# A DLRM tower with bilinear interactions: plain fp32 matmuls of 64 rows in two row halves, in place of split fp32r matmuls of 128 rows

## The edit

The kernel is rebuilt. The embeddings and the matrices stay plain fp32: no parts, no copies of them by DMA, no folds. A pair of fields (2m, 2m+1) fills the 128 partitions after one transpose, 64 each. A bilinear event (a "block") is two matmuls of 64 rows and 128 output columns, one from the lower and one from the upper 64 partitions, into two PSUM banks, and one multiply of both banks by the pair q. There are 120 blocks and 8 "inner" events (the pairs of fields within two pairs) for each chunk. Chunks have 256, 512, 512, 512 and 256 samples. Selection comes in batches of 8 matmuls of 512 columns, 31 batches for each chunk. The weights of the dense layers stay in SBUF; the matrices (no longer stored twice) are loaded straight to their place. GpSimd still makes 512 gathers of 128 rows each, in a ring of six pairs. PSUM still holds three tiles.

```diff
-NB = 256
-NCH = B // NB
-XR, PR, UR, ER, SR, WR = 3, 6, 4, 4, 2, 2
-LAG = 5
+CHUNKS = [(0, 256), (256, 512), (768, 512), (1280, 512), (1792, 256)]
+XR, PR, SLOTS, RR = 3, 8, 20, 6
+def event_plan():
+    events, col = [], 0
+    for q in range(1, NP):
+        for m in range(q):
+            events.append(Event("block", m, q, col))
+            col += 2 * D
+        if q % 2:
+            events.append(Event("inner", q - 1, q, col))
+            col += D
+    return events, col
+BATCH = 8
+LAG = 3
+PREP_HERE = {m: (ROW_START[m] - 8 if m > 4 else ROW_START[4] - 7) for m in range(4, NP)}
+PREP_BEFORE = {0: 108, 1: 112, 2: 116, 3: 121}
...
-        split_k = sb("split_k", [128, KCOLS], F32R)
-        leaf_q = sb("leaf_q", [128, NG, 2 * NB])
-        emb = sb("emb", [128, UR, 2, 2, NB], F32R)
-        parts = sb("parts", [128, YR, 2, NB], F32R)
-        plain = sb("plain", [128, YR, NB])
+        kern = sb("kern", [128, KCOLS])
+        emb = sb("emb", [128, SLOTS, FC])
+        rows = sb("rows", [128, RR, FC // 128, 2, D])
+        prod = sb("prod", [128, PR, 2, FC])
...
+            def gather(c, m):
+                p = NP * c + m
+                if p >= RR:
+                    pool.wait_ge(prep_filled, p - RR + 1)
...
             def multiply(c, e):
...
+                if ev.kind == "block":
+                    q = emb[:, slot(c, ev.q):slot(c, ev.q) + 1, 0:n]
+                    nc.vector.tensor_tensor(prod[:, s, :, 0:n], tile[:, :, 0:n], q.to_broadcast([128, 2, n]),
+                                            ALU.mult).then_inc(mult_done, 1)
+                else:
+                    nc.vector.tensor_tensor(prod[D:2 * D, s, 0, 0:n], tile[D:2 * D, 0, 0:n],
+                                            emb[D:2 * D, slot(c, ev.m), 0:n], ALU.mult)
+                    nc.vector.tensor_tensor(prod[0:D, s, 0, 0:n], tile[0:D, 1, 0:n],
+                                            emb[0:D, slot(c, ev.q), 0:n], ALU.mult).then_inc(mult_done, 1)
-            def fold(c, b):
-                dve.wait_ge(mult_done, count(c, NE, 2 * b + 2))
-                s = 2 * b % PR
-                nc.vector.tensor_tensor(prod[:, s:s + 2, :, 0], prod[:, s:s + 2, :, 0], prod[:, s:s + 2, :, 1],
-                                        ALU.add).then_inc(folded, 1)
...
-                for o, f, _ in ev.owners:
-                    col, n = KAT[2 * ev.pair + f, ev.leaf]
-                    for half in range(2):
-                        at = col + half * n * H
-                        dst = tiles[e % XR][:, o * FC + half * NB:o * FC + (half + 1) * NB]
-                        nc.tensor.matmul(dst, split_k[:, at:at + 128], emb[:, ev.pair % UR, f, 0, :],
-                                         start=True, stop=False)
-                        last = nc.tensor.matmul(dst, split_k[:, at:at + 128], emb[:, ev.pair % UR, f, 1, :],
-                                                start=False, stop=True)
-                last.then_inc(tile_done, 1)
+                if x >= XR:
+                    pe.wait_ge(mult_done, x - XR + 1)
+                tile = tiles[x % XR]
+                if ev.kind == "block":
+                    p = emb[:, slot(c, ev.m), 0:n]
+                    nc.tensor.matmul(tile[:, 0, 0:n], kern[0:D, ev.col:ev.col + 2 * D], p[0:D],
+                                     start=True, stop=True)
+                    nc.tensor.matmul(tile[:, 1, 0:n], kern[D:2 * D, ev.col:ev.col + 2 * D], p[D:2 * D],
+                                     start=True, stop=True).then_inc(tile_done, 1)
+                else:
+                    nc.tensor.matmul(tile[D:2 * D, 0, 0:n], kern[0:D, ev.col:ev.col + D],
+                                     emb[0:D, slot(c, ev.m), 0:n], start=True, stop=True)
+                    nc.tensor.matmul(tile[0:D, 1, 0:n], kern[D:2 * D, ev.col:ev.col + D],
+                                     emb[D:2 * D, slot(c, ev.q), 0:n], start=True, stop=True).then_inc(tile_done, 1)
...
+            def select(c, k):
+                n = CHUNKS[c][1]
+                pe.wait_ge(mult_done, NE * c + BATCH_END[k] + 1)
...
+                for i in range(BATCH):
+                    e, o = UNITS[BATCH * k + i]
+                    _, strip, row = z_place(BATCH * k + i)
+                    done = nc.tensor.matmul(
+                        zacc[32 * strip:32 * strip + 32, 0:n], sel[:, 32 - row:64 - row],
+                        prod[:, (NE * c + e) % PR, o, 0:n],
+                        start=first and i < 4, stop=final and i >= BATCH - 4)
+                done.then_inc(selected, 1)
```

More of the change, by code:

```diff
@@ L66, in event_plan @@
[L66 to L92, removed]
@@ L95 @@
[L95 to L121, removed]
@@ L140 @@
[L140 to L153, removed]
@@ L156 @@
[L156 to L175, removed]
@@ L178, in count, with __init__ @@
[L178 to L185, removed]
+FC = 512
+CHUNKS = [(0, 256), (256, 512), (768, 512), (1280, 512), (1792, 256)]
+NCH = len(CHUNKS)
+LAST = NCH - 1
+XR, PR, SLOTS, RR = 3, 8, 20, 6
+class Event:
+    def __init__(self, kind, m, q, col):
+        self.kind, self.m, self.q, self.col = kind, m, q, col
+        self.width = 2 if kind == "block" else 1
+def event_plan():
[8 more added lines that the diff above has]
+    return events, col
@@ new lines @@
+EVENTS, KCOLS = event_plan()
+NE = len(EVENTS)
+ROW_START = {q: min(n for n, ev in enumerate(EVENTS) if ev.q == q) for q in range(1, NP)}
+K_END = {q: max(ev.col + ev.width * D for ev in EVENTS if ev.q == q) for q in range(1, NP)}
+CTX_UNITS = CTX // 2
+UNITS = [(n, o) for n, ev in enumerate(EVENTS) for o in range(ev.width)]
+BATCH = 8
+NBATCH = len(UNITS) // BATCH
+assert NBATCH * BATCH == len(UNITS) and len(UNITS) + CTX_UNITS == 64 * NZ
+BATCH_END = [UNITS[BATCH * k + BATCH - 1][0] for k in range(NBATCH)]
@@ new lines, with z_place @@
+BATCH_OF = {n: max(u // BATCH for u, (x, _) in enumerate(UNITS) if x == n) for n in range(NE)}
+LAG = 3
+def z_place(u):
+    at = u + CTX_UNITS
+    return at // 64, at % 4, 2 * (at % 64 // 4)
+Z_END = [max(u // BATCH for u in range(len(UNITS)) if z_place(u)[0] == z) for z in range(NZ)]
+SELECT_AT = {}
+for _k in range(NBATCH):
+    SELECT_AT.setdefault(BATCH_END[_k] + LAG, []).append(_k)
+PREP_HERE = {m: (ROW_START[m] - 8 if m > 4 else ROW_START[4] - 7) for m in range(4, NP)}
+PREP_BEFORE = {0: 108, 1: 112, 2: 116, 3: 121}
@@ L188, in dlrm_tower, with tiles_of, landed @@
+MLP_AT = [9, 12, 15, 18, 21, 24, 27]
+SLOT_FREE = {m: (next(n for n, ev in enumerate(EVENTS) if ev.kind == "block" and (ev.m, ev.q) == (m, NP - 1))
+                 if m < NP - 2 else NE - 1) for m in range(NP)}
+def tiles_of(c):
+    first, n = CHUNKS[c]
+    return range(first // 128, (first + n) // 128)
+def landed(c, m):
+    p = NP * c + m
+    return sum(16 * 2 * len(tiles_of(x // NP)) for x in range(p % RR, p + 1, RR))
 def dlrm_tower(nc, dense_t, ids, tables, w1, b1, w2, b2, w3, kmat, ident_in, sel_in, out):
-    ids_v = ids.rearrange("(c t p) f -> c p t f", t=BT, p=128)
@@ L272, in _ @@
         @block.gpsimd
         def _(pool):
[L274 to L287, removed]
+            def gather(c, m):
+                p = NP * c + m
+                if p >= RR:
+                    pool.wait_ge(prep_filled, p - RR + 1)
+                for f in range(2):
+                    for n, t in enumerate(tiles_of(c)):
+                        field = 2 * m + f
@@ L299, in chunk @@
-            def chunk(c, first, last):
-                for g in range(2, NG):
-                    gather(c, g)
-                if first:
-                    for g in range(NG - ER, NG):
-                        pool.wait_ge(gathered[g % ER], 2 * GF * BT * 16)
-                    for p in POOL_PIECES:
-                        k_low_part(p)
-                    pool.wait_ge(k_low_pool, len(POOL_PIECES))
-                if not last:
-                    for g in range(NG - ER, NG):
-                        pool.wait_ge(gathered[g % ER], count(c, 2 * GF * BT * 16, 2 * GF * BT * 16))
-                    load_ids(c + 1)
-                    gather(c + 1, 0)
-                    gather(c + 1, 1)
@@ L318, in _ @@
-            load_ids(0)
-            gather(0, 0)
-            gather(0, 1)
-            chunk(0, True, False)
-            with pool.Fori(1, NCH - 1) as c:
-                chunk(c, False, False)
-            chunk(NCH - 1, False, True)
+                        ).then_inc(gathered[p % RR], 16)
+            pool.wait_ge(ids_in[0], 16)
+            for m in range(NP):
+                gather(0, m)
+            pool.wait_ge(ids_in[1], 16)
+            for c in range(1, NCH):
+                for m in range(NP):
+                    gather(c, m)
@@ L420, in _, with load_dense @@
-            for p in range(SR):
-                stage(p)
+            def load_dense(c):
+                first, n = CHUNKS[c]
+                sp.wait_ge(z_kept, NZ * c + 1)
+                for s in range(4):
+                    sp.dma_start(zs[32 * s:32 * s + 4, 0, 0:n],
```

(196 more changed lines are left out.)

405 lines of the change are left out of this document (89 added, 316 removed).

## What the kernel has to compute

```python
e = jnp.stack([tbl_0[ids[:, 0]], ..., tbl_31[ids[:, 31]]], axis=1)   # [2048, 32, 64]
# kernel: [64, 496, 64]; ROW_IDX, COL_IDX = np.triu_indices(32, k=1)
p = e[:, ROW_IDX]
q = e[:, COL_IDX]
z = jnp.einsum('bne,hne,bnh->bn', p, kernel, q)                       # [2048, 496]
h = jnp.concatenate([z, dense_ctx], axis=1)                           # [2048, 512]
h = jnp.maximum(h @ W_top1 + b_top1, 0.0)                             # 512 -> 512
h = jnp.maximum(h @ W_top2 + b_top2, 0.0)                             # 512 -> 256
y = h @ W_top3                                                        # 256 -> 1
```

## Baseline

| | |
|---|---|
| time, median of 3 runs | 1049.59 us (1048.8 to 1052.17) |
| span of the profiled execution | 1050.4 us |
| TensorE matmul (PE), busy | 984.8 us (94%), 8550 records |
| VectorE (DVE), busy | 854.4 us (81%), 842 instructions |
| of that: multiplies / folds / low parts of embeddings | 652.7 / 137.4 / 55.9 us |
| GpSimd (POOL), busy | 538.6 us (51%), 529 instructions |
| ScalarE (ACT), busy | 152.7 us (15%) |
| DMA, moved | 131.54 MB, mean 125 GB/s |
| mean granted TensorE clock | 0.992 |
| chain that ended last | PE 82%, DMA 5%, SPq 5%, issue 3%, POOL 3%, DVE 2%, ACT 1% |

### One profiled run, no edit

How to read it: one execution, slowest core, us unless ns; L and a number is a source line. 1 busy time by engine, 2 the same in 40 slices (tenths; PEclk the granted TensorE clock), 3 DMA queues, 4 the chain that set the end, 5 groups by cost and what they waited for, 6 DMA issues and landing times.

```text
span 1050.4 us, 23185 instructions
## 1 busy us (share of the span) xinstructions
PE 984.8 (94%) x8550; PEld 755.4 (72%) x8550; DVE 854.4 (81%) x842; ACT 152.7 (15%) x376; POOL 538.6 (51%) x529
## 2 busy tenths in 40 slices
PE   0498999999999999999999999999999999999999
PEld 0366667777767777787767777777777877777776
DVE  1378799789987899778988899888997889888993
ACT  1222332111011101120101110111011200111101
POOL 5774577765465644556365534656535553660000
PEclk9989999999999999999999999999999999999999
DMA  4587677644355433554256433554335542563320
GB/s 130 146 223 212 174 212 188 178 111 100 85 140 161 111 81 93 145 144 105 61 138 162 120 92 84 145 161 107 84 93 146 140 109 61 125 187 91 84 79 1
DMA packets 90537, 131.54 MB, mean 125 GB/s; under 512 B 22472, under 2 KB 39248, under 8 KB 90448
## 3 DMA queue, kind: packets, MB, share of 16 engines
q1 hardware_dynamic: 73808, 113.12, 39.2%
q0 software_dynamic: 16640, 17.07, 8.0%
HBM read 46.21 MB, written 0.01 MB: 44 GB/s over the span
## 4 chain that ended last, share of the span: by engine, by line
PE 82%; DMA 5%; SPq 5%; issue 3%; POOL 3%; DVE 2%; ACT 1%; DVEq 0%; POOLq 0%
PE tile L597 26%; PE zacc L632 22%; PE tile L599 22%; PE misc L662 5%; PE misc L645 3%; PE misc L666 3%; POOL rows L288 2%; DMA spare<-in_kmat 2%; DMA emb<-parts 2%; SPq L350 1%; DVE prod L542 1%; SPq L349 1%; SPq L361 1%; DVE split_k L521 1%; PE misc L670 1%
## 5 line engine op out<-in xcount | busy, mean ns | idle before, releaser
L542 DVE TENSOR_TENSOR prod<-tile,leaf_q 128x1024 f32<-128x1024 f32 (+1 forms) x576 | 652.7, 1160 | 121.8 <-PE tile L599 116.9
L288 POOL DMA_INDIRECT rows<-in_tbl,ids_sb x512 | 520.3, 1016 | 365.7 <-PE misc L645 201.6
L597 PE MATMUL tile<-emb,split_k 128*128 128x256 f32 x2176 | 583.3, 303 | 23.9 <-issue 9.4
L599 PE MATMUL tile<-emb,split_k 128*128 128x256 f32 x2176 | 540.3, 284 | 0.0
L597 PEld LDWEIGHTS tile<-emb,split_k 128*128 128x128 f32 x2176 | 416.1, 191 | 120.2 <-issue 73.4
L599 PEld LDWEIGHTS tile<-emb,split_k 128*128 128x128 f32 x2176 | 418.1, 192 | 1.1
L632 PE MATMUL zacc<-prod,sel 128*32 128x256 f32 x3526 | 297.2, 388 | 0.1
L632 PEld LDWEIGHTS zacc<-prod,sel 128*32 128x32 f32 x3526 | 109.2, 109 | 88.6 <-issue 3.1
L551 DVE TENSOR_TENSOR prod<-prod 128x1024 f32<-128x1024 f32 x112 | 137.4, 1227 | 3.8
L458 ACT CAST parts<-misc 128x256 fp32r<-128x256 f32 x128 | 47.8, 374 | 415.5 <-PE misc L645 406.3
L527 DVE TENSOR_TENSOR parts<-plain,parts 128x256 fp32r<-128x256 f32 x128 | 55.9, 437 | 44.2 <-ACT plain L459 44.0
(11 more groups left out here) (22 smaller groups left out, 63.3 us busy)
## 6 DMA issues: line engine op xcount, KB each, us to landing
emb<-parts SPq DMA_DIRECT2D x512, 128.0 KB
leaf_q<-plain SPq DMA_DIRECT2D x256, 64.0 KB
spare<-in_kmat SPq DMA_DIRECT2D x31, 512.0 KB, 4.5
spare<-in_w SPq DMA_DIRECT2D x42, 256.0 KB
rows<-in_tbl,ids_sb POOLq DMA_INDIRECT x512
zs<-in_dense_t SPq DMA_DIRECT2D x64, 2.0 KB
rows<-in_w SPq DMA_DIRECT2D x4, 256.0 KB, 3.7
parts<-in_w SPq DMA_DIRECT2D x2, 256.0 KB, 4.9
```

Source lines behind the costliest of these rows:

```text
L288: pool.indirect_dma_start(rows[:, g % ER, t, f, :], None, tables[field], bass.IndirectOffsetOnAxis(ap=ids_sb[:, t, field:field + 1], axis= ...
L542: nc.vector.tensor_tensor(prod[:, e % PR, 0:n].rearrange("p o h b -> p o (h b)"), tiles[e % XR][:, 0:n * FC].rearrange("p (o x) -> p o x", ...
L597: nc.tensor.matmul(dst, split_k[:, at:at + 128], emb[:, ev.pair % UR, f, 0, :], start=True, stop=False)
L599: last = nc.tensor.matmul(dst, split_k[:, at:at + 128], emb[:, ev.pair % UR, f, 1, :], start=False, stop=True)
```

## Expected

The prediction took TensorE to bound the kernel before, with 82% of the chain of waits and VectorE close behind. TensorE's 811 us plus 15, 37, 15 and 15 us of waits and losses gave 893 us, range 850 to 965.

## Timing with the edit

The edit saved 12.7% of the run time.

The changed kernel takes 916.39 us (median of 4 runs, 916.15 to 918.17) against 1049.19 us for the kernel before on the same chip: a ratio of 0.8728, 95% interval 0.8702 to 0.8753, or 133 us less. The profiled execution has a span of 914.4 us.

The account below looks back on a forecast made before the run.

Parts of the forecast that it names:

- the running together of the row halves: Bilinear matmuls on TensorE: two halves side by side, 0.85 us per event of 512 samples, 437 us for 128 x 4.
- One large term of the sum: TensorE's visits to another kind of matmul: some 0.15 us each, about 62 per chunk in five chunks, 46 us.
- the start: Chunk 0: TensorE waits for gathers in the first rows of pairs, ending near 130 us for 94 of work, so 37 us.
- chunk 1: Beginning of chunk 1: eight gathers per pair cost about 15 us more.
- waits for VectorE: 256-sample chunks: multiplies at 0.684 us per event about equal TensorE's share, some 15 us of waiting in both.
- the tail: End of the kernel: the tail's waits and small losses add 15 us.
- the forecast's terms (893 and 437 us): Bilinear matmuls, strongest way to the other side: halves run one after the other, adding 437 us, some 1310; slower 0.11.
- 811 us: TensorE's summed work over the whole kernel: bilinear events, selection, dense layers, transposes and excursions.

## Review

### Why the prediction was right, and where it was wrong

The forecast was 893 us, in a range of 850 to 965; the changed kernel took 916.4 us, 13% less than before. The direction held, and so did the running together of the row halves. One large term of the sum was mis-sized by some 59 us, too low; four smaller ones, too high by some 37 us together (the start by 4, chunk 1 by 15, waits for VectorE by 7, the tail by 11), made up for part of it. That they did so was luck.

**Main cause.** TensorE paces both kernels, but for the start and chunk 0 of the kernel before, and the change gives it less to do. Two things carry it. (1) The two 64-row matmuls of an event run together in the two row halves of the array: with both put into one half the kernel took 1320 us, 404 more. Since they run together, an event of 512 samples takes 0.86 us, and all events 437 us, against 520 us for the 4352 fp32r matmuls of before. (2) Against chunks of 256 samples, those of 512 halve the number of times that TensorE leaves the bilinear matmuls for another kind and comes back. With the new matmuls but chunks of 256 samples the kernel took 1003 us: 46 us of the 133 are had without the wide chunks, and 87 come with them, some 65 of those from excursions and some 19 from waits for VectorE that chunks of 256 samples have. Most of the 46 come before chunk 1 begins, where the kernel before waited for its matrices to be loaded and split. Wide chunks in the kernel before were not tried, so how much they would have given there is open. The granted clock was 0.992 on the mean before and 1.00 after; by that, the clock's part in the 133 us is at most some 8 us (an estimate, 0.8% of 1050).

**Right: the halves run together.** No row of the kernel before had two row halves in it; the forecast took it over from the four column strips of the selection, eight matmuls of which took 1.00 us in place of 3.4. The trace after shows the halves 0.01 us apart. The Trainium skill, in TensorE: Matmul & The Clock Gate, Part 3, shows matmuls in different row groups, of 32 rows each, starting about 4 ns apart. This trace agrees that they run together, with the starts of the two 64-row halves mostly 6 to 7 ns apart. Had the halves run one after the other, the forecast's terms (893 and 437 us) add up to 1330 us and not to the 1310 that it gives; with both in one half the kernel took 1320.

**Right: VectorE does not pace it, where this was tried.** With folds cut from 1024 to 16 elements the kernel before took 1050.9 us, unchanged within 0.3%, though its VectorE had been 81% busy. Chunk 0 has no folds, so that holds for the chunks behind it. With every block multiply halved the changed kernel took 8 us less, all of it in the two chunks of 256 samples; the forecast had 15 us there. The long waits that name VectorE in the changed kernel (178 us of weight loads) nearly all cost nothing: with the multiplies halved they fell to 63 us, and the kernel gained 8.

**Wrong: the price of an excursion.** The step "each excursion to another kind of matmul costs some 0.15 us, 46 us in all" was mis-sized: the price is 0.35 us, and the sum about 105 us. The 0.15 us is only what the selection's own records take too long (1.00 us for two rounds of 0.427). The way in and the way back were left out, though the trace of the kernel before shows both: the last fp32r matmul lay 0.21 us ahead of the selection (600.74 to 600.95), where its neighbours lay 0.12 apart, and the first one behind it (601.95) held the next up for 0.22:

```profile
602.17 0.28 PE L599 MATMUL tile<-emb,split_k 128*128 128x256 f32 x1
```

In a chunk of 512 samples the passes add up to 191 us (events 109.2, selection 52.9, dense layers 22.2, transposes 6.8) and the chunk takes 213.0: 21.9 us for 62 excursions. With batches of 4 in place of 8, 31 more batches for each chunk, the kernel took 951 us, +35; a batch that stands directly beside a transpose or a dense step shares its way out and back, so the added ones cost 0.26 us on average.

**Also wrong: which visits cost it.** The forecast counted every visit to another kind alike. By the traces, what costs is the change between full array, row halves and column strips. In the kernel before, the bilinear matmuls use the full array, as transposes do, and two transposes in between cost nothing; in the changed kernel with chunks of 256 samples, whose bilinear matmuls lie in row halves, the same two cost 0.36 us. Timelines of PE, before and then with the new matmuls:

```profile
605.08 0.28 PE L599 MATMUL tile<-emb,split_k 128*128 128x256 f32 x1
605.21 0.38 PE L645 MATMUL misc<-ident,rows 128*128 128x128 f32 x2
605.34 0.36 PE L597 MATMUL tile<-emb,split_k 128*128 128x256 f32 x1
605.54 0.28 PE L599 MATMUL tile<-emb,split_k 128*128 128x256 f32 x1
...
609.78 1.91 PE L632 MATMUL zacc<-prod,sel 128*32 128x256 f32 x12
611.62 0.38 PE L597 MATMUL tile<-emb,split_k 128*128 128x256 f32 x1
```

```profile
604.06 0.38 PE L312 MATMUL tile<-emb,kern 64*128 64x256 f32 x1
...
604.37 0.44 PE L345 MATMUL misc<-ident,rows 128*128 128x128 f32 x2
604.74 0.48 PE L312 MATMUL tile<-emb,kern 64*128 64x256 f32 x1
...
605.06 0.38 PE L312 MATMUL tile<-emb,kern 64*128 64x256 f32 x1
```

From 605.08 to 605.54 are 0.46 us, and the work is 0.45 (two fp32r matmuls of 0.12 and two transposes of 0.107, as four take 0.22 us longer than two); from 604.06 to 605.06 are 1.00 us for 0.64 of work. The Trainium skill, in TensorEngine Tiling (Array Packing), Key Properties, states that a change of tiling mode drains TensorE; these traces agree, with 0.35 us on average for a visit at 256 columns as at 512, and nothing for the transposes that need no such change. So the row halves have a price of their own: in each chunk 16 visits to transposes, 7 to dense steps and 8 to inner events now cost it. The kernel before had 288 costly visits, all of them selections, the changed kernel has 300, and with chunks of 256 samples it had 486. The wide chunks bring the count back to that of before. No run changed the arrangement alone, so this is read from the traces and not shown by an experiment.

By this a middle chunk of the kernel before adds up: 102.2 us of passes, some 11 for 36 selections, 2 for 23 transposes and dense steps, one gap of 2.3 at its end whose cause stays open, and some 5 for seven batches of selection that use only two of the four strips (the 12 records at 609.78 took 1.84 us, where 16 over four strips took 1.00). The sum is 122.5 us, against 122.6 measured, and leaves next to no room for waits for VectorE. Chunk 0 does not add up so: it took 146.6 us, and PE stood idle for 21 of them.

**Partly wrong: the start.** Chunk 0 was to end near 130 us with 37 us lost to gathers. It ended at 140.5 us with about 33 us lost: 84.5 us of passes, 19 us of excursions (54 of them) and 4 us of waits for VectorE leave 33 (28.3 us to the first bilinear matmul, 2.3 of waiting for a gather, and, by an estimate from the spacing of the records up to 35.7 us, some 3 in which they lay twice as far apart as later). The further 15 us in chunk 1 never came: the waits of transposes for gathered rows are five, all before 33 us. Chunk 1 took 201.0 us, and the next chunk 213.0; 11.1 of these 12 us are the shorter dense layers of a 256-sample chunk. The gathers for chunk 1 had landed in time. So 811 us became about 870 with the true price of excursions; with 33 for the start, 8 for VectorE and some 4 for the tail the sum is 915.

**What the forecast did not have: chunk 0 of before.** The new matmuls saved little in steady state as long as they stayed at 256 columns: 120.5 us for each chunk against 122.6 us before (735.8 / 6). Ten us of cheaper events are given back by 4 us more selection (no folds halve it) and by 4 us more of everything beside the passes (some 21 us of excursions and 3.5 of waits for VectorE, in place of 20.5 us of visits, two-strip batches and the gap). By the profiled spans the kernel with chunks of 256 gains 49 us, and 36 of them lie ahead of the first bilinear matmul of chunk 1, at 142.5 us in place of 178.4. There the kernel before splits the matrices into parts as they arrive, selects without folds, and waits for the copies. Busy time by stage, in the trace of the kernel before and then in that of the changed kernel with eight chunks of 256 (us; PE, PEld, DVE, ACT, POOL with counts; granted clock, DMA share, GB/s), each for chunk 0:

```profile
31.70:178.40 146.70, 125.76 (x1091) 93.38 (x1089) 117.37 (x114) 41.27 (x66) 97.58 (x87) 0.97 0.72 193
```

```profile
28.70:142.50 113.80, 111.14 (x1025) 60.53 (x1024) 81.73 (x134) 7.41 (x20) 74.50 (x80) 1.00 0.17 43
```

PE stood idle for 21 us of that stage before, and for 3 us after; DMA was 72% busy there before and 17% after. One wait of that stage before stands out, ScalarE's for the matrices that it splits:

```profile
ACT split_k L448 <- DMA spare<-in_kmat: 65.2, 23, 5.3
```

Which part of the old first chunk cost how much was not tried on its own.

### What to carry to other kernels

Count how often TensorE changes between full array, column strips and row halves, and read the price from the spacing of starts: into the visit, inside it and out of it, not from the visit alone. By these traces, moving the main matmuls into row halves gives visits to full-array work, transposes above all, a price that they did not have before. Wider matmuls and visits placed side by side make the count smaller; here the wide chunks gave 87 of the 133 us. When an engine that is 81% busy is suspected, shorten its work with the rest left alone: if only its idle time grows, it was not the bound.

### What the hardware showed that was not expected

- A visit to the selection in column strips costs 0.34 to 0.35 us, from row halves as from the full array, and whether its matmuls have 256 or 512 columns: 0.09 in, 0.15 inside, 0.10 back. Transposes cost 0.36 us between matmuls in row halves and nothing between matmuls of the full array.
- Two plain fp32 matmuls of 64 rows, 128 columns of weights and 512 of data run fully side by side, 0.86 us for both, the same as one alone.
- In the changed kernel the records of 256-column bilinear matmuls lie 0.42 us apart up to 35.7 us and 0.21 us from 37.0 us on, a factor of two, while the granted clock is given as 1.00 for all of that stretch. By the spacing, TensorE ran at the lower of its two levels at first. It had waited for gathers until 32.8 us, and from there to the change it was at work. Timeline of PE, changed kernel:

```profile
32.78 0.66 PE L345 MATMUL misc<-ident,rows 128*128 128x128 f32 x2 [2.25 <-DMA rows<-in_tbl,ids_sb]
...
35.24 0.63 PE L312 MATMUL tile<-emb,kern 64*128 64x256 f32 x1
...
35.67 0.63 PE L312 MATMUL tile<-emb,kern 64*128 64x256 f32 x1
...
36.99 0.38 PE L312 MATMUL tile<-emb,kern 64*128 64x256 f32 x1
...
37.21 0.38 PE L312 MATMUL tile<-emb,kern 64*128 64x256 f32 x1
```
